# Gate and up from unscaled four-bit codes, and a new order of VectorE's work in delta attention

## What was changed

In the four-bit stage gate and up are multiplied with the codes as they are, which float16 holds exactly, so each input block takes 2 matmuls in place of 3. The scale of an output and input block is applied to each partial sum after the matmul. A partial sum goes to one of a ring of four banks. ScalarE copies the first of each kind, scaled, to an accumulator in SBUF, and VectorE adds the other three, scaled. Silu and h read the accumulators. Norm steps stand between these sums. Gate and up tiles are decoded without the multiplication by scales and without a low part; ScalarE converts them. The y banks and the down product stay. The transposes of the next sequence use the ring's banks and come after the last sum. In delta attention VectorE's scaled values move ahead of the last pair of lower blocks, and the scaled keys ahead of the output sum.

```diff
                     if not last:
                         if c == 0:
                             wait(dve, ev["p_done"], i)
-                        lower_blocks(nxt, c)
+                        lower_blocks(nxt, c, range(NG - 1))
+                        if c == 0:
+                            key_decay(nxt, chain)
+                        wait(dve, ev["rhs_ready"], i, c + 1)
+                        scaled_values(nxt, c)
+                        lower_blocks(nxt, c, (NG - 1,))
                     if c + 1 < TT:
                         new_state(i, c)
+                    if not last:
+                        scaled_keys(nxt, c)
                     output(i, c)
                     if not last:
-                        if c == 0:
-                            key_decay(nxt, chain)
-                        scaled_values(nxt, c)
-                        scaled_keys(nxt, c)
                         attention_blocks(nxt, c)
...
+RINGS = 4
...
+        w_gu = s.sb("w_gu", [P, JC, 2, W], F16)
+        w_hi, w_lo = s.sb("w_hi", [P, JC, W], F16), s.sb("w_lo", [P, JC, W], F16)
+        NPART = 2 * KC
+        scl16, gu_scl = s.sb("scl16", [P, JC * NPART], F16), s.sb("gu_scl", [P, JC * NPART], F32)
...
+            k, d = m - 2, (m - 2) // KINDS
+            if is_down(k):
+                act.wait_ge(val_ready, d + 1)
+                act.activation(w_hi[:, d, :], val[:, d % 2, :], ACT.Copy).then_inc(hi_cut, 1)
+            else:
+                act.wait_ge(bits_ready, k + 1)
+                act.activation(w_gu[:, d, k % KINDS, :], as_f16(k), ACT.Copy, scale=2.0 ** 14).then_inc(code_cut, 1)
...
-            def product(out, j, kind):
-
-                for k in range(KC):
-                    hi, lo = (w[:, j, kind, k * P:(k + 1) * P] for w in (w_hi, w_lo))
-                    pe.matmul(out[:, :], hi, ln.hi[:, k, :], start=(k == 0), stop=False)
-                    pe.matmul(out[:, :], hi, ln.lo[:, k, :], start=False, stop=False)
-                    mm = pe.matmul(out[:, :], lo, ln.hi[:, k, :], start=False, stop=(k == KC - 1))
-                return mm
+            def free(i, n):
+                if n % NPART < 2:
+                    pe.wait_ge(ev["started"].sem, ev["started"].upto(i, 2 * (n // NPART) + n % NPART + 1))
+                else:
+                    pe.wait_ge(ev["folded"].sem, ev["folded"].upto(i, (NPART - 2) * (n // NPART) + n % NPART - 1))
+
+            def partial(i, j, kind, k):
+
+                n = j * NPART + 2 * k + kind
+                if n >= RINGS:
+                    free(i, n - RINGS)
+                out, codes = part_ps[n % RINGS], w_gu[:, j, kind, k * P:(k + 1) * P]
+                pe.matmul(out[:, :], codes, ln.hi[:, k, :], start=True, stop=False)
+                pe.matmul(out[:, :], codes, ln.lo[:, k, :], start=False, stop=True).then_inc(ev["part_ready"].sem, 1)
...
+                for j in range(JC):
                     if first:
-                        pe.wait_ge(hi_cut, KINDS * j + kind + 1)
-                        pe.wait_ge(lo_cut, KINDS * j + kind + 1)
-
-                for j in range(JC):
-                    decoded(j, 0)
-                    pe.wait_ge(ev["silu_ready"].sem, ev["silu_ready"].upto(i, j))
-                    product(g_ps, j, 0).then_inc(ev["gate_ready"].sem, 1)
-                    decoded(j, 1)
-                    pe.wait_ge(ev["h_ready"].sem, ev["h_ready"].upto(i, j))
-                    product(u_ps, j, 1).then_inc(ev["up_ready"].sem, 1)
+                        pe.wait_ge(code_cut, 2 * (j + 1))
+                        if j >= 2:
+                            pe.wait_ge(hi_cut, j - 1)
+                            pe.wait_ge(lo_cut, j - 1)
+                    for k in range(KC):
+                        for kind in range(2):
+                            partial(i, j, kind, k)
                     if 1 <= j < JC - 1:
                         down(i, j - 1)
...
                 down(i, JC - 2)
                 if not last:
-                    ln.transposes(pe, i + 1, range(2, KC))
+                    pe.wait_ge(ev["folded"].sem, ev["folded"].upto(i))
+                    ln.transposes(pe, i + 1)
                 down(i, JC - 1)
...
+            def start(i, j):
+                for kind, acc in enumerate((g_acc, u_acc)):
+                    n = j * NPART + kind
+                    act.wait_ge(ev["part_ready"].sem, ev["part_ready"].upto(i, n + 1))
+                    if j >= 2:
+                        if kind:
+                            act.wait_ge(ev["h_ready"].sem, ev["h_ready"].upto(i, j - 1))
+                        else:
+                            act.wait_ge(ev["silu_ready"].sem, ev["silu_ready"].upto(i, j - 1))
+                    act.activation(acc[:, j % 2, :], part_ps[n % RINGS][:, :], ACT.Copy, scale=gu_scl[:, n:n + 1]).then_inc(ev["started"].sem, 1)
+
             def trip(i, first, last):
                 for j in range(JC):
                     if first:
                         decode_between(act, decode_act, j)
-                    act.wait_ge(ev["gate_ready"].sem, ev["gate_ready"].upto(i, j + 1))
+                    start(i, j)
+                    act.wait_ge(ev["folded"].sem, ev["folded"].upto(i, (NPART - 2) * (j + 1) - 1))
                     if j >= 2:
                         act.wait_ge(ev["h_ready"].sem, ev["h_ready"].upto(i, j - 1))
-                    act.activation(silu[:, j % 2, :], g_ps[:, :], ACT.Silu, scale=1.0 / (XS * FS)).then_inc(ev["silu_ready"].sem, 1)
+                    act.activation(silu[:, j % 2, :], g_acc[:, j % 2, :], ACT.Silu, scale=1.0 / XS).then_inc(ev["silu_ready"].sem, 1)
                     act.wait_ge(ev["h_ready"].sem, ev["h_ready"].upto(i, j + 1))
...
+            def fold(i, j, k, kind):
+                n, acc = j * NPART + 2 * k + kind, (g_acc, u_acc)[kind]
+                dve.wait_ge(ev["part_ready"].sem, ev["part_ready"].upto(i, n + 1))
+                if k == 1:
+                    dve.wait_ge(ev["started"].sem, ev["started"].upto(i, 2 * j + kind + 1))
+                else:
+                    dve.wait_ge(ev["folded"].sem, ev["folded"].upto(i, (NPART - 2) * j + 2 * (k - 2) + kind + 1))
+                dve.scalar_tensor_tensor(out=acc[:, j % 2, :], in0=part_ps[n % RINGS][:, :], scalar=gu_scl[:, n:n + 1], in1=acc[:, j % 2, :],
+                                         op0=ALU.mult, op1=ALU.add).then_inc(ev["folded"].sem, 1)
...
+                    between = []
                     for _ in range(1 if j == BEHIND else 2):
                         if behind and j != BEHIND + 1:
-                            behind.pop(0)()
+                            between.append(behind.pop(0))
                     if ahead and j >= AHEAD and j != AHEAD + TT + 1:
-                        ahead.pop(0)()
+                        between.append(ahead.pop(0))
+                    for k in range(1, KC):
+                        for kind in range(2):
+                            fold(i, j, k, kind)
+                        if k < KC - 1 and between:
+                            between.pop(0)()
+                    while between:
+                        between.pop(0)()
                     dve.wait_ge(ev["silu_ready"].sem, ev["silu_ready"].upto(i, j + 1))
-                    dve.wait_ge(ev["up_ready"].sem, ev["up_ready"].upto(i, j + 1))
+                    dve.wait_ge(ev["folded"].sem, ev["folded"].upto(i, (NPART - 2) * (j + 1)))
                     if j >= 2:
                         dve.wait_ge(ev["lo_ready"].sem, ev["lo_ready"].upto(i, j - 1))
-                    dve.scalar_tensor_tensor(out=h[:, j % 2, :], in0=u_ps[:, :], scalar=HS / (XS * FS), in1=silu[:, j % 2, :],
+                    dve.scalar_tensor_tensor(out=h[:, j % 2, :], in0=u_acc[:, j % 2, :], scalar=HS / XS, in1=silu[:, j % 2, :],
```

More of the change, by code:

```diff
@@ L1226, in scaled_pair, with lower_blocks @@
                 return ins
-            def lower_blocks(i, c):
+            def lower_blocks(i, c, pairs):
                 wait(dve, ev["e_ready"], i, 2 * c + 2)
[L1230 to L1233, removed]
+                wait(dve, ev["kk_ready"], i, 2 * c + (2 if NG - 1 in pairs else 1))
+                for u in pairs:
                     ins = scaled_pair(NL, ncj, c, u, 1)
-                ins.then_inc(ev["nl_ready"].sem, 1)
+                if NG - 1 in pairs:
+                    ins.then_inc(ev["nl_ready"].sem, 1)
             def attention_blocks(i, c):
@@ L1325, in begin @@
                 for c in range(TT):
-                    lower_blocks(0, c)
+                    lower_blocks(0, c, range(NG))
                     attention_blocks(0, c)
@@ L2370, in fp4_ffn @@
         x_stored = s.sem("x_stored")
-        w_hi, w_lo = s.sb("w_hi", [P, JC, KINDS, W], F16), s.sb("w_lo", [P, JC, KINDS, W], F16)
-        words, scl = s.sb("words", [P, LOADS, W], I32), s.sb("scl", [P, LOADS, W], F16)
+        w_gu = s.sb("w_gu", [P, JC, 2, W], F16)
+        w_hi, w_lo = s.sb("w_hi", [P, JC, W], F16), s.sb("w_lo", [P, JC, W], F16)
+        NPART = 2 * KC
```

(107 more changed lines are left out.)

## The computation

```python
def _L0_attn_ref(...):            # delta attention, 6 heads of 64, token by token
    def step(S, inputs):
        q_t, k_t, v_t, g_t, b_t = inputs
        S = S * jnp.exp(g_t)[..., None, None]
        kv = jnp.einsum('bhk,bhkv->bhv', k_t, S)
        u = b_t[..., None] * (v_t - kv)
        S = S + jnp.einsum('bhk,bhv->bhkv', k_t, u)
        return S, jnp.einsum('bhk,bhkv->bhv', q_t * scale, S)
    ...
def _L1_ffn_ref(x, gate_up_packed, gate_up_scales, down_packed, down_scales):
    ...  # _dequant_fp4: eight 4-bit codes per int32, looked up, times a float16 scale per group of 128 inputs
    w_gu = _dequant_fp4(gate_up_packed, gate_up_scales, GROUP_SIZE)   # 2 x 1408 outputs, 512 inputs
    w_down = _dequant_fp4(down_packed, down_scales, GROUP_SIZE)       # 512 outputs, 1408 inputs
    gate_up = jnp.einsum('bsh,oh->bso', x, w_gu)
    gate, up = (gate_up[..., :I], gate_up[..., I:])
    h = jax.nn.silu(gate) * up
    y = jnp.einsum('bsi,hi->bsh', h, w_down)
    rms = jnp.sqrt(jnp.mean(y * y, axis=-1, keepdims=True) + EPS)
    return y / rms
x = L0_attn_hidden_states                                             # 8 x 512 x 512, float32
x = x + _layernorm(_L0_attn_ref(_layernorm(x), ...))
x = x + _layernorm(_L0_ffn_ref(_layernorm(x), ...))                   # ternary weights
x = x + _layernorm(_L1_attn_ref(_layernorm(x), ...))                  # rotary attention
x = x + _layernorm(_L1_ffn_ref(_layernorm(x), ...))
```

## Baseline

| | us |
|---|---|
| median of 3 runs (lowest, highest) | 3655.13 (3654.89, 3669.61) |
| the profiled execution, its own time | 3663.52 |
| its span in the profile | 3661.5 |
| PE busy in the span | 3142.4 (86%) |
| DVE busy | 2140.9 (58%) |
| ACT busy | 1131.5 (31%) |
| POOL busy | 924.7 (25%) |

### Its profile

The page is one execution under the profiler, slowest core; times in us unless marked ns, Lnnn a source line. Parts: engine busy times, 40 slices in busy tenths (PEclk is TensorE's granted clock), DMA queues, the critical chain, the costliest instruction groups (busy, mean ns, idle before and its releaser), DMA issues. The chain is left out here.

```text
span 3661.5 us, 70723 instructions
## 1 busy us (share of the span) xinstructions
PE 3142.4 (86%) x28567; PEld 1791.7 (49%) x28608; DVE 2140.9 (58%) x4148; ACT 1131.5 (31%) x2102; POOL 924.7 (25%) x716
## 2 busy tenths in 40 slices
PE   4799999899998726999996888888888689999998
PEld 2567767677676602444443434444444234444443
DVE  4555645656545268888887666766677563233322
ACT  3134232332331133333332344333433232122221
POOL 0111211312112014677772111111111051111111
PEclk9899889999898557999998999999999799999999
DMA  2000110101000033000000000000000140000000
GB/s 86 13 13 2 36 36 3 36 2 36 24 2 25 24 126 115 1 0 0 0 1 21 1 2 1 1 1 1 1 1 1 31 113 12 11 11 11 11 12 23
DMA packets 40853, 78.02 MB, mean 21 GB/s; under 512 B 4104, under 2 KB 8968, under 8 KB 40584
## 3 DMA queue, kind: packets, MB, share of 16 engines
q1 hardware_dynamic: 40584, 74.06, 6.3%
HBM read 57.27 MB, written 16.78 MB: 20 GB/s over the span
## 5 line engine op out<-in xcount | busy, mean ns | idle before, releaser
L2608 DVE SCALAR_TENSOR_TENSOR fp_h<-fp_up,fp_silu 128x512 f32<-128x512 f32 x88 | 60.8, 691 | 397.0 <-PE fp_up L2491 201.4
L2109 ACT ACTIVATE ra_prob<-ra_t 128x512 f32<-128x512 f32 (+3 forms) x512 | 196.7, 438 | 163.4 <-PE ra_t L1988 159.5
L2220 DVE TENSOR_REDUCE ra_mx<-ra_s 128x1 f32<-128x128 f32 x448 | 194.2, 475 | 86.4 <-PE ra_s L1963 82.6
L2564 POOL TENSOR_TENSOR fp_h_lo<-fp_h,fp_h_hi 128x512 f16<-128x512 f32 x88 | 107.8, 1224 | 517.4 <-ACT fp_h_hi L2540 517.4
L1186 DVE SCALAR_TENSOR_TENSOR da_acc<-da_b,da_taps,da_acc 128x511 f32<-128x511 f32 (+2 forms) x216 | 160.3, 744 | 113.4 <-ACT da_acc L905 107.7
L1609 PE MATMUL tf_y<-tf_w,tf_h_lo 128*128 128x512 bf16 x512 | 194.6, 380 | 12.9 <-DVE tf_h_lo L1731 11.6
L1608 PE MATMUL tf_y<-tf_w,tf_h_hi 128*128 128x512 bf16 x472 | 179.8, 381 | 24.0 <-DVE tf_h_lo L1731 23.9
L1686 POOL TENSOR_TENSOR tf_sq<-tf_h 128x512 f32<-128x512 f32 x120 | 178.2, 1485 | 84.3 <-DVE tf_h L1726 83.1
L1629 PE MATMUL tf_z<-tf_xT_hi,tf_w 128*128 128x512 f16 x512 | 195.9, 383 | 1.4 <-DVE tf_xT_lo L231 1.4
L1630 PE MATMUL tf_z<-tf_xT_lo,tf_w 128*128 128x512 f16 x512 | 195.6, 382 | 0.0
L1691 POOL TENSOR_TENSOR tf_total<-tf_total,tf_sq 128x512 f32<-128x512 f32 x120 | 170.2, 1418 | 9.4
(11 more groups left out here) (387 smaller groups left out, 8204.7 us busy)
## 6 DMA issues: line engine op xcount, KB each, us to landing
fp_words<-fp_words SPq DMA_DIRECT2D x33, 256.0 KB
da_x_in<-x SPq DMA_DIRECT2D x8, 1024.0 KB, 5.5
da_x_res<-x SPq DMA_DIRECT2D x8, 1024.0 KB, 5.5
mixed<-da_x_res SPq DMA_DIRECT2D x8, 1024.0 KB, 4.3
io_x<-mixed SPq DMA_DIRECT2D x8, 1024.0 KB, 13.5
out<-io_x SPq DMA_DIRECT2D x8, 1024.0 KB, 4.3
fp_scl<-fp_scales SPq DMA_DIRECT2D x33, 128.0 KB
tq_stage<-W_fc_T SPq DMA_DIRECT2D x16, 256.0 KB, 5.2
```

The source lines that it names most:

```text
L2109: act.activation(wedge(j, e, k), t_ps[step(j, k, e) % RING][:, k * P:T], ACT.Exp, scale=SCORE_SCALE).then_inc(ev["exp_done"].sem, 1)
L2220: dve.reduce_max(mx[:, j % 2, t, e:e + 1], banks[e][:, 0:(t + 1) * P], AX).then_inc(ev["mx_ready"].sem, 1)
```

## Expected

TensorE paced the four-bit stage before; after, a VectorE and ScalarE chain was to hold a steady sequence at 87 us, no gain. Sum: 3655 - 28 (delta attention) + 6 (first sequence) + 2 (handovers) = 3635 us, range 3580 to 3700.

## Timing with the edit

About level: a run takes 0.39% less time than it did.

The kernel after takes 3657.09 us and the kernel before, run beside it, 3668.74 us (medians of 20 runs each). The ratio is 0.9961, interval [0.9946, 0.9976]: 0.4% faster, 12 us between the medians. The 3655.13 us of the kernel before at the top was the median of three runs; over 20 runs its median is 13.6 us higher.

The account below looks back on a forecast made before the run.

Parts of the forecast that it names:

- Faster by over 0.5%: Whole kernel: the outcome of a gain above 0.5%, given a chance of 0.44.
- The four-bit stage: no gain in a steady sequence: Four-bit feed-forward: fewer matmuls save nothing, as a VectorE and ScalarE chain takes 66 + 15 + 6 = 87 us per sequence.
- The sequence boundary: Four-bit feed-forward, between sequences: transposes, four copies of y and the first copy follow one another, about 6 us.
- The first sequence loses: Four-bit feed-forward, first sequence: decoding and sums share VectorE, 6 us lost.
- A fall of TensorE's granted clock in the four-bit stage, the strongest way to the other side: Four-bit feed-forward: TensorE about 80% busy is granted 0.83, 5 us more per sequence plus slower sums, ending at 3700 us.
- Delta attention: the wait for the scaled keys is removed, 28 us: Delta attention: scaled keys come before the output sum, so about 28 us go over 21 places, less 2 for handovers elsewhere.
- the two waits that it names: Delta attention: TensorE's 31.5 us in 18 waits for the scaled keys, and the output sum's own wait of 29.2 us.

## Afterwards

### Why the prediction was wrong in its size

The forecast was 20 us off 3655, to 3635; measured were 12 us between the medians, a ratio of 0.9961 [0.9946, 0.9976]. "Faster by over 0.5%", its likeliest case, did not come; 0.4% did. The measured 3657 us lies inside the range of 3580 to 3700, 22 us above the forecast. Of these, 13.6 us are the base: 3655 was the median of three runs, and 20 runs of the kernel before give 3668.7. The rest is mainly the size of one term, the one on which the forecast rested.

**The four-bit stage: no gain in a steady sequence. Right.** The step was that 88 matmuls fewer per sequence save nothing, because VectorE's sums, silu, h, the cut of h and ScalarE's opening copy of the next chunk form a chain as long as before. Forecast 87 us per sequence; measured 87.07, against 87.22 before. Between 3100 and 3600 us VectorE waited 97.3 us in 64 waits for the copy. With the copies moved ahead of the cut and nothing else changed, a sequence took 78.43 us and the kernel 3607 us in place of 3657: that order had taken back 8.6 of the 18 us of matmuls. That the total came out to the tenth is luck, as two errors cancel: sums start every 0.66 us, not 0.60, and the copy takes 0.67 us, not 0.60, so a chunk without norm steps comes to about 6.2 us (a chunk of 7.12 us less two steps of 0.46), not 6.0, or 68 us in 11 chunks in place of 66; the norm steps add 12.5 us, by the distances of the chunks' first sums, in place of 15. The sequence boundary adds the 6 us forecast.

**The first sequence loses. Right.** Forecast 6 us. From the stage's first load to the first copy of y it took 129.1 us before (2906.92 to 3036.04) and 136.3 after (2899.91 to 3036.22), 7.2 more. The rest of the stage was 3.4 us shorter than before, so the whole stage lost 3.8 us.

**A fall of TensorE's granted clock in the four-bit stage, the strongest way to the other side: did not come.** From 3100 to 3600 us TensorE was busy 84 to 87 us of every 100 and was granted 0.98 to 1.00.

**Delta attention: the wait for the scaled keys is removed, 28 us. Wrong by half; this is the step that failed.** It said that over 21 places (three in each of seven sequences) TensorE's wait goes and the time with it, and set only 2 us against it for waits that come elsewhere. The 28 us are not worked out there: the two waits that it names, 1.75 and 1.2 us each, come to 37 and 26 us over 21 places. The wait for the keys did go, all 31.5 us of it between 300 and 1150 us, but TensorE's wait for the right-hand side of the next solve grew there from 7.2 to 30.0 us. That leaves 8.7 us, and the recurrence's four chunks in the sequences of that stretch, 1 to 6, fell by 9.4 us in sum (279.9 to 270.5). With sequence 0 the chunks fell by 15.9 us (326.3 to 310.4) and the stage by 14.0. With the new order alone, and the four-bit stage as before, the kernel took 3655.9 us, ratio 0.9967 [0.9941, 0.9993]: within the intervals that is the whole measured gain. The granted clock does not explain the missing half: weighted by time it was 0.84 in these chunks before and 0.83 after.

**The main cause of the measured outcome: VectorE became the engine that TensorE waits for in delta attention.** Once the keys come early, TensorE arrives at the solve of the next chunk while VectorE is still at the residual add (behind chunk 0) or the layer norm (behind chunk 1). Its wait for the right-hand side grew from 7.2 to 30.0 us, and with the new order alone, the four-bit stage untouched, it was 28.2. In the old order VectorE did the add while TensorE did the products that stood behind the wait for the keys: in sequence 4 TensorE began these at 819.39 us, VectorE the add at 820.71, and TensorE then waited 0.20 us at the solve. The sequences that lack one of the two steps point the same way: sequence 0 has no residual add and gained 6.5 us (46.4 to 39.9, and 39.9 in every profile of the new order), while sequences 1 to 5 have both steps and gained 1.3 each (mean 47.3 to 46.0, though single ones lay between 43.3 and 50.4 before). Sequence 6, without the layer norm, gained 3.1 here but 0.2 with the new order alone. With the add cut to 8 of 512 columns the new order takes 278.9 us in these chunks and the kernel 3621 us; the old order with the same cut takes 317.0 and 3660. Without the whole add the reorder is worth 38 us of chunks (317.0 less 278.9).

**The wait costs more than its length where the clock falls behind it.** In the kernel after, the 12 matmuls behind the 2.45 us wait of sequence 4 take 1.51 us where the same 12 take 0.88 with the short add; the four chunks have a granted clock of 0.81 against 0.97, and differ by 8.7 us (46.03 and 37.32), four times what the add itself lost (3.46 to 1.36 us). Time times granted clock gives 37.3 and 36.2 us, so by this estimate about 1 us of the 8.7 is left without the clock. Behind that wait the granted clock was 0.50 from 820 to 825 us, the lower of TensorE's two levels, 1.2 of 2.4 GHz. The Trainium skill, "TensorE: Matmul & The Clock Gate", section "HAM oscillation — how this bites in real kernels", describes a kernel that waits between short bursts of matmuls and falls back to the half rate again and again. The trace agrees in this: in each of sequences 1 to 5 this wait, 2.44 to 2.45 us, is followed by the 12 matmuls in 1.51 us. The chunks of the kernel before had falls as well, with granted clocks of 0.74 to 0.92. Which idle makes the clock fall is open. In sequence 6 a wait of 2.44 us was followed by the same 12 matmuls in 0.88 us, and with the short add so was a wait of 2.23 us. With the short add, too, sequence 3 took 45.8 us at a granted clock of 0.78 where sequences 4 and 5, the same code, took 37.3 at 0.97. So the short add took away the long wait, but most of the 31.5 us that it saved in the new order came through the clock (0.83 on average with the whole add, 0.91 with the short one), and no run shows that the add's wait alone decides it.

In the profiled pair the terms are -14.0 us in delta attention and +3.8 in the four-bit stage, 10 us in all, near the 12 between the medians. Rotary attention differs by +6.5 with unchanged code, for which the forecast had nothing: it takes 975 us in both profiles with the old order of delta attention and 979 to 982 in the four with the new one, and why stays open. A profiled pair cannot give the size of a change this small; the medians of 20 runs can.

### What to carry to other kernels

A wait that is removed from one engine is worth its length only as far as the next releaser is early: before counting it over all its places, look at what the other engine still has in its queue at each place, and treat places with extra work (here a residual add and a norm in two of three) apart. Here 31.5 us of waits went and 22.8 us came back in another one. When matmuls are traded for elementwise work, write down the chain through the in-order queues, from the last instruction of one tile to the first of the next; here one copy standing behind one cut held a sequence at 87 us, and with that order alone changed a sequence took 78.4 us and the kernel 50 us less.

### What the runs showed of the hardware

**An add on VectorE held up by GpSimd.** The residual add behind chunk 0 takes 3.46 us after and took 2.49 before, for the same four instructions. GpSimd's lines (start, duration), first of the kernel after:

```profile
814.09 1.47 POOL L1063 TENSOR_TENSOR da_rg<-da_mats,da_g 128x768 f32<-128x768 f32 x1 [0.20 <-PE da_b L624]
```

```profile
822.50 2.02 POOL L1063 TENSOR_TENSOR da_rg<-da_mats,da_g 128x768 f32<-128x768 f32 x1 [3.50 <-PE da_b L624]
```

After, GpSimd starts its product at 814.09 and the add begins at 814.45 under it; before, in the same sequence, the add began first, at 820.71, and it is GpSimd's product that takes 2.02 us in place of 1.47. In the kernel with the short add in the new order, four adds of 8 columns took 1.36 us in five sequences, where the product was already running, and 0.39 us in the one where they began before it (661.99 us against 663.22). The Trainium skill, "SBUF — State Buffer", section "Who interferes with whom", says that a VectorE instruction with two inputs in SBUF and a GpSimd instruction that reads SBUF exclude each other, whichever starts second waiting. The trace agrees with this, and the order of the two starts decides which one takes longer: with the new order alone the add took 3.46 us and the product 1.47 in five sequences, while in the one where the add began first (961.26 us against 961.72) they took 2.49 and 3.37. So the reorder brought the add forward into GpSimd's product, which is a part, up to 1 us per sequence, of the backlog above.
